# Degree sums in four 32-column groups, joined by a selector matmul

**Profiler page.** How to read it: one execution, slowest core, us unless ns; L and a number is a source line. 1 busy time by engine, 2 the same in 40 slices (tenths; PEclk the granted TensorE clock), 3 DMA queues, 4 the chain that set the end, 5 groups by cost and what they waited for, 6 DMA issues and landing times.

```text
span 653.4 us, 7300 instructions
## 1 busy us (share of the span) xinstructions
PE 564.2 (86%) x2966; PEld 223.4 (34%) x2966; DVE 564.2 (86%) x307; ACT 29.7 (5%) x51; POOL 1.1 (0%) x9
## 2 busy tenths in 40 slices
PE   3799999999886998779897798878979689999896
PEld 3744443332221322223222232222322126366564
DVE  6899999969899697996989969797897969899796
ACT  5510000000000000000000000000000002000000
POOL 0000000000000000000000000000000000000000
PEclk9699999999999999999999999999999999999999
DMA  8999999999999999999999999999999999999992
GB/s 344 430 424 428 427 429 427 427 431 427 427 430 428 428 427 431 427 427 431 426 428 429 430 427 426 432 424 430 430 427 427 428 429 426 428 428 424 427 417 106
DMA packets 21503, 272.92 MB, mean 418 GB/s; under 512 B 2672, under 2 KB 2928, under 8 KB 4720
## 3 DMA queue, kind: packets, MB, share of 16 engines
q1 hardware_dynamic: 19872, 270.54, 97.5%
q10 hardware_dynamic: 1616, 2.16, 0.9%
HBM read 270.60 MB, written 2.10 MB: 417 GB/s over the span
## 4 chain that ended last, share of the span: by engine, by line
DMA 62%; PE 33%; DVE 2%; ACT 1%; issue 1%; SPq 0%; DVEq 0%
DMA ring<-adj 56%; PE agg L492 23%; PE deg L500 6%; DMA ring<-adj_parts 5%; PE p_mm L454 2%; DMA proj<-x 1%; DVE proj L291 1%; PE h_tr L466 1%; PE p_mm L466 1%; DVE var L298 0%; DVE neg_mean L288 0%; ACT h_t L216 0%; PE x_tr L440 0%; DVE tmp_sb L360 0%; DVE proj L309 0%
## 5 line engine op out<-in xcount | busy, mean ns | idle before, releaser
L492 PE MATMUL agg<-ring,proj 128*64 128x512 f32 x1792 | 398.8, 595 | 56.8 <-DMA ring<-adj 54.6
L333 DVE TENSOR_TENSOR acc<-acc,ring 128x2048 f32<-128x2048 f32 x143 | 327.8, 2292 | 45.2 <-DMA ring<-adj 39.8
L492 PEld LDWEIGHTS agg<-ring,proj 128*64 128x64 f32 x1792 | 128.6, 137 | 322.0 <-issue 222.6
L333 DVE TENSOR_TENSOR lead<-lead,ring 128x2048 f32<-128x2048 f32 x50 | 114.6, 2292 | 23.7 <-DMA ring<-adj 17.0
L500 PE MATMUL deg<-ring,ones 128*64 128x512 f32 (+1 forms) x296 | 59.7, 543 | 8.8 <-DMA ring<-adj 7.5
L500 PEld LDWEIGHTS deg<-ring,ones 128*64 128x64 f32 x296 | 21.5, 137 | 44.7 <-issue 38.5
L492 PE MATMUL agg<-ring,x_t 128*64 128x256 f32 x256 | 28.8, 380 | 3.2 <-DMA ring<-adj_parts 2.4
L492 PE MATMUL agg<-ring,proj_more 128*64 128x256 f32 x256 | 29.2, 380 | 0.9 <-DMA ring<-adj_parts 0.9
L250 ACT COPY agg_sb<-agg 128x512 f32<-128x512 f32 (+1 forms) x9 | 4.8, 539 | 543.8 <-PE agg L492 543.8
L360 DVE RECIPROCAL tmp_sb<-tmp_sb 128x512 f32<-128x512 f32 (+1 forms) x9 | 27.0, 2998 | 0.3
L492 PEld LDWEIGHTS agg<-ring,x_t 128*64 128x64 f32 x256 | 19.0, 137 | 13.4 <-issue 5.0
(11 more groups left out here) (54 smaller groups left out, 110.8 us busy)
## 6 DMA issues: line engine op xcount, KB each, us to landing
ring<-adj SPq DMA_DIRECT2D x112, 2048.0 KB, 31.3
ring<-adj_parts SPq DMA_DIRECT2D x12, 2048.0 KB, 31.1
ring<-adj_parts SPq DMA_DIRECT2D x7, 1024.0 KB, 32.9
proj<-x SPq DMA_DIRECT2D x4, 512.0 KB, 5.9
out<-x_t ACTq DMA_DIRECT2D x7, 256.0 KB, 9.5
ring<-adj_parts SPq DMA_DIRECT2D x1, 512.0 KB, 31.1
ring<-adj_parts SPq DMA_DIRECT2D x2, 256.0 KB, 27.5
out<-x_t ACTq DMA_DIRECT2D x2, 128.0 KB, 4.7
```

What stands on the lines that cost most here:

```text
L333: nc.vector.tensor_tensor(to[:, :], so_far[:, :], piece(j), ALU.add).then_inc(pieces_added, grown)
L492: last = nc.tensor.matmul(agg[half * D:(half + 1) * D, 0:width], weights(first + t), at[:, t, half, :], start=(first + t == 0), stop=(firs ...
```

**Starting point.**

- median of three runs (lowest, highest): 654.95 us (654.92, 655.35)
- the profiled execution: its time, its span: 655.2 us, 653.4 us
- PE (TensorE matmul) busy: 564.2 us, 86%
- DVE (VectorE) busy: 564.2 us, 86%
- ACT (ScalarE) busy: 29.7 us, 5%
- HBM read: 270.60 MB
- degree matmuls (L500) busy: 59.7 us from `ring`, 17.4 us from `acc`

**Reference program.**

```python
h = jnp.maximum(_layernorm(x, axis=-1), 0.0)
deg = jnp.sum(adj, axis=1, keepdims=True)
nb_agg = adj @ h / jnp.maximum(deg, 1.0)
out = x + relu(jnp.concatenate([h, nb_agg], axis=1) @ W.T)
```

**Modification.** The degree sums go to a bank of their own, `quarters` (formerly `x_tr[1]`), in four column groups of 32: even and odd tiles of each half of the rows have their own group. ScalarE copies the bank to `quarters_sb`, and one matmul with the 128 x 128 selector `pick` adds the two groups of each half and spreads the sums over the 64 partitions of each half in `deg`. VectorE's `finish` waits for that (`deg_ready`). The last two quarter pieces and the folded quarter of `lead` are still summed in two groups of 64 (`degrees_on`), straight into `deg` on top of the selector's result. The chunk loop is peeled by one more chunk, so that the selector matmul follows the second chunk of the next group. `proj_more` becomes smaller and `x_t` keeps more of the last projections, which makes room for the new tiles.

```diff
--- before.py
+++ after.py
@@ -55,15 +55,19 @@
         def sem(name):
             return ctx.enter_context(nc.semaphore(name))
 
+
+        KEPT = 5 * C
         ring = sb("ring", [P, RING * PIECE])
         acc = sb("acc", [P, PIECE])
         lead = sb("lead", [P, PIECE])
         proj = sb("proj", [P, NT * D])
-        proj_more = sb("proj_more", [P, NT * D // 2])
+        proj_more = sb("proj_more", [P, NT * D - KEPT])
         h_t = sb("h_t", [P, NT * D])
         x_t = sb("x_t", [P, NT * D])
         agg_sb = sb("agg_sb", [P, C])
         tmp_sb = sb("tmp_sb", [P, C])
+        quarters_sb = sb("quarters_sb", [P, C])
+        pick = sb("pick", [P, P])
         ident = sb("ident", [P, P])
         ones = sb("ones", [P, D])
         w1 = sb("w1", [P, P])
@@ -77,12 +81,9 @@
 
         xh = proj
         sq = acc
-
-        HALF = NT * D // 2
-
         def proj_last(tile):
             at = tile * D
-            return x_t[:, at:at + D] if at < HALF else proj_more[:, at - HALF:at - HALF + D]
+            return x_t[:, at:at + D] if at < KEPT else proj_more[:, at - KEPT:at - KEPT + D]
 
         agg = bank("agg")
         deg = bank("deg")
@@ -92,6 +93,9 @@
         x_banks = [x_tr, [agg, deg]]
         p2_banks = [h_tr, p_mm]
         root = x_tr[0]
+
+        quarters = x_tr[1]
+        Q = P // 4
 
         x_landed = [sem(f"x_landed{c}") for c in range(CH)]
         w_landed = sem("w_landed")
@@ -117,6 +121,9 @@
         pieces_added = sem("pieces_added")
         acc_read = sem("acc_read")
         finished = sem("finished")
+        pick_zeroed = sem("pick_zeroed")
+        quarters_read = sem("quarters_read")
+        deg_ready = sem("deg_ready")
         root_ready = sem("root_ready")
         agg_read = sem("agg_read")
         finish_chain = sem("finish_chain")
@@ -184,9 +191,15 @@
             nc.gpsimd.memset(w2[:, :], 0.0).then_inc(w_zeroed, 1)
             nc.gpsimd.memset(ones[:, :], 1.0).then_inc(finished, 1)
             nc.gpsimd.memset(ident[:, :], 0.0).then_inc(ident_zeroed, 1)
+            nc.gpsimd.memset(pick[:, :], 0.0).then_inc(pick_zeroed, 1)
             pool.wait_ge(ident_zeroed, 1)
             nc.gpsimd.affine_select(out=ident[:, :], in_=ident[:, :], compare_op=ALU.not_equal, fill=1.0, base=0,
                                     pattern=[[-1, P]], channel_multiplier=1).then_inc(consts_ready, 1)
+
+            pool.wait_ge(pick_zeroed, 1)
+            for i in range(4):
+                pool.wait_ge(consts_ready, i + 1)
+                nc.gpsimd.memset(pick[i * Q:i * Q + 1, i // 2 * D:(i // 2 + 1) * D], 1.0).then_inc(consts_ready, 1)
 
         @block.scalar
         def _(act):
@@ -248,22 +261,33 @@
             def copy_aggregate(used, n, width):
                 act.wait_ge(pieces_used, used)
                 nc.scalar.copy(agg_sb[:, 0:width], agg[:, 0:width]).then_inc(agg_read, 1)
-                act.wait_ge(finished, n + 2)
+
+            def copy_quarters(n, width):
+                act.wait_ge(acc_read, n + 2)
+                nc.scalar.copy(quarters_sb[:, 0:width], quarters[:, 0:width]).then_inc(quarters_read, 1)
 
             with act.Fori(0, LAST - 1) as g:
                 copy_aggregate(g * NP + NP, g, C)
+                copy_quarters(g, C)
+                act.wait_ge(finished, g + 2)
                 act.dma_start(out[g], x_t[:, bass.ts(g, C)]).then_inc(out_stored, 16)
             act.wait_ge(out_stored, 16 * (LAST - 1))
             for f in range(CH * BPC):
                 act.wait_ge(projected_last, f + 1)
                 at = f * C
-                dst = x_t[:, at:at + C] if at < HALF else proj_more[:, at - HALF:at - HALF + C]
+                dst = x_t[:, at:at + C] if at < KEPT else proj_more[:, at - KEPT:at - KEPT + C]
                 nc.scalar.copy(dst, p2_banks[f // 2 % 2][f % 2][:, :]).then_inc(proj_last_ready, 1)
             copy_aggregate(WHOLE, LAST - 1, C)
+            copy_quarters(LAST - 1, C)
+            act.wait_ge(finished, LAST + 1)
             act.dma_start(out[LAST - 1], x_t[:, (LAST - 1) * C:LAST * C]).then_inc(out_stored, 16)
             copy_aggregate(WHOLE + RING, LAST, PC)
+            copy_quarters(LAST, PC)
+            act.wait_ge(finished, LAST + 2)
             act.dma_start(out[LAST][:, 0:PC], x_t[:, LAST * C:LAST * C + PC]).then_inc(out_stored, 16)
+            copy_quarters(LAST + 1, PC)
             copy_aggregate(WHOLE + 2 * RING, LAST + 1, PC)
+            act.wait_ge(finished, LAST + 3)
             act.dma_start(out[LAST][:, PC:C], x_t[:, LAST * C + PC:NG * C]).then_inc(out_stored, 16)
             act.wait_ge(out_stored, 16 * (LAST + PARTS))
 
@@ -354,7 +378,7 @@
 
             def finish(n, width, columns):
                 tmp, here = tmp_sb[:, 0:width], x_t[:, columns]
-                dve.wait_ge(acc_read, n + 2)
+                dve.wait_ge(deg_ready, n + 1)
                 nc.vector.tensor_scalar(tmp, deg[:, 0:width], 1.0, None, ALU.max).then_inc(finish_chain, 1)
                 dve.wait_ge(finish_chain, n * STEPS + 1)
                 nc.vector.reciprocal(tmp, tmp).then_inc(finish_chain, 1)
@@ -431,7 +455,7 @@
 
         @block.tensor
         def _(pe):
-            pe.wait_ge(consts_ready, 1)
+            pe.wait_ge(consts_ready, 5)
 
             def transposes(c, src, banks, done):
                 for b in range(BPC):
@@ -494,11 +518,26 @@
                 return last
 
             def degrees(src, tiles, width, first=False, final=False):
+
+                at = src.rearrange("p (t h c) -> p t h c", t=tiles, h=2)
+                for t in range(tiles):
+                    for half in range(2):
+                        i = 2 * half + t % 2
+                        last = nc.tensor.matmul(quarters[i * Q:(i + 1) * Q, 0:width], ones[:, 0:Q], at[:, t, half, :],
+                                                start=(first and t < 2), stop=(final and t >= tiles - 2))
+                return last
+
+            def add_quarters(n, width):
+                pe.wait_ge(quarters_read, n + 1)
+                return nc.tensor.matmul(deg[:, 0:width], pick[:, :], quarters_sb[:, 0:width], start=True, stop=True)
+
+            def degrees_on(src, tiles, width):
+
                 at = src.rearrange("p (t h c) -> p t h c", t=tiles, h=2)
                 for t in range(tiles):
                     for half in range(2):
                         last = nc.tensor.matmul(deg[half * D:(half + 1) * D, 0:width], ones[:, :], at[:, t, half, :],
-                                                start=(first and t == 0), stop=(final and t == tiles - 1))
+                                                start=False, stop=True, skip_group_check=True)
                 return last
 
             def proj_whole(tile):
@@ -520,14 +559,17 @@
                                  stop=True).then_inc(root_ready, 1)
                 degrees(acc[:, :], tiles, width, final=True).then_inc(acc_read, 1)
 
-            whole_chunk(0, 0)
+            for k in range(2):
+                whole_chunk(0, k)
             with pe.Fori(0, LAST - 1) as g:
-                for k in range(1, NCH):
+                for k in range(2, NCH):
                     whole_chunk(g, k)
                 pe.wait_ge(agg_read, g + 1)
                 whole_chunk(g + 1, 0)
                 close(g * NP + NP, C, TP, bass.ts(g, C))
-            for k in range(1, NCH):
+                whole_chunk(g + 1, 1)
+                add_quarters(g, C).then_inc(deg_ready, 1)
+            for k in range(2, NCH):
                 whole_chunk(LAST - 1, k)
                 if k == DIRECT[-1]:
                     project_last()
@@ -545,6 +587,8 @@
                 last.then_inc(pieces_used, S)
                 if m == 0:
                     close(WHOLE, C, TP, slice((LAST - 1) * C, LAST * C))
+                if m == 1:
+                    add_quarters(LAST - 1, C).then_inc(deg_ready, 1)
             pe.wait_ge(agg_read, LAST + 1)
 
             for i, (at, width) in enumerate(TAIL):
@@ -557,18 +601,20 @@
                     pe.wait_ge(finished, LAST + 2)
                     degrees(src[:, PIECE:2 * PIECE], TL, PC, first=True)
                 if width < PIECE // 2:
+                    degrees_on(src, tiles, PC)
                     if i == len(TAIL) - 1:
-                        degrees(src, tiles, PC)
                         pe.wait_ge(pieces_added, FOLDED)
-                        degrees(lead[:, 0:PIECE // 4], TL // 4, PC, final=True).then_inc(acc_read, 1)
-                    else:
-                        degrees(src, tiles, PC)
+                        degrees_on(lead[:, 0:PIECE // 4], TL // 4, PC).then_inc(deg_ready, 1)
                 last = aggregate(src, tiles, at * TL // PIECE, proj_last, PC)
                 if i == 0:
                     close(WHOLE + RING, PC, TL, slice(LAST * C, LAST * C + PC))
+                if i == 1:
+                    add_quarters(LAST, PC).then_inc(deg_ready, 1)
+                if at == (CLOSED + 1) * PIECE:
+                    add_quarters(LAST + 1, PC)
```

(2 more changed lines are left out.)

**Forecast.** Bound by the adjacency stream, with TensorE setting the end after 623.27 us: 2.6 us freed, less selector (0.4 to 0.6) and shape changes (0.9), gives some 1.2 us; 0.9 us taken off, forecast 654.1 us, range 653.4 to 655.4.

**Outcome.** Change in run time: -0.15%.

The changed kernel takes 654.30 us (median of 22 runs, 653.84 to 654.67) against 655.06 us for the kernel before (median of 22, 654.58 to 657.38). The ratio is 0.9985, with a 95% interval of 0.9979 to 0.9991: faster by 0.15%, 0.76 us by the medians, and within 0.2%. The two profiled executions differ by about 1 us: 654.14 us and a span of 652.3 us, against 655.2 and 653.4.

What follows compares the result with a forecast made beforehand.

Steps and rivals of the forecast that it cites:

- Work saved during the stream counts for nothing: Seven earlier groups: TensorE time saved there only lengthens waits for data, since DMA stays full until the last slice.
- Four groups overlap where two alternated, and the sums halve: Three degree sums after 623.27 us, 5.4 us together: four column groups of 32 overlap, freeing about 2.6 us.
- The selector and the shape changes take back 1.3 to 1.5 us: TensorE's last stretch: added selector matmul costs 0.4 to 0.6 us, six new column-shape changes about 0.9 us.
- The selector's result reaches VectorE in time: Before the last stretch: the selector result should reach VectorE while it is still adding pieces.
- The fold on VectorE is a ceiling of 1.4 us: Kernel end: fold ends at 645.57 us, so the divisor starts hardly before 646.25 instead of 647.62; gain at most 1.4 us.
- the chain after 623 us: Last stretch: the chain of waits runs on TensorE from 623.27 us without another DMA, so savings there can count.
- The forecast's 1.2 us for TensorE: Last stretch: TensorE's net gain, about 2.6 us freed less the selector and six shape changes.
- The step from 1.2 us to the 0.9 us of the forecast: Whole kernel: TensorE gains some 1.2 us, under a ceiling of 1.4 us, yet 0.9 us is taken off.
- The way in which it would be slower: Last stretch: groups don't overlap, nothing saved, selector and shape changes add about 1.5 us, near 656.4 us; slower chance 0.11.

**Why the prediction was right.**

The forecast was 654.1 us, a gain of 0.9 us within 0.2%; measured were 654.30 us, 0.76 us less than before by the medians. In the traces the divisor's first step, with which VectorE's last `finish` begins, starts 1.02 us earlier. The main cause is the one the prediction named: three degree sums of the last 512 rows, on the TensorE chain that sets the end, went from 1.95 + 1.73 + 1.73 = 5.41 us to 1.07 + 1.00 + 1.00 = 3.07 us. With the sums of these rows alone put back the kernel took 655.27 us (655.21 for the kernel before beside it); with these alone changed it took 654.18 us.

*Work saved during the stream counts for nothing.* Right. With only the earlier sums changed, TensorE was busy 13.7 us less and the time stayed (ratio 0.9999); the DMA engines are full until the last slice either way.

*Four groups overlap where two alternated, and the sums halve.* Right: with all matmuls of these sums in one group of 32, a sum took 3.57 us and the kernel 661.58 us; with two of the old sums in one group of 64, the last of the three took 3.45 us. So one, two and four groups take about 3.5, 1.73 and 1.00 us for 16 instructions. The Trainium skill, page "TensorE: Matmul & The Clock Gate", section "Part 3: Packing small matmuls — row/col tiling", says that small matmuls placed in different tiles of the array run concurrently; the trace agrees, 3.57 / 1.00 = 3.6 times for four groups of float32.

*The selector and the shape changes take back 1.3 to 1.5 us.* Right. The selector took 0.63 us (forecast 0.4 to 0.6). Six changes of column shape were priced at 0.15 us each, 0.9 us together. The lines of the chain of waits before that this is read against, with the last degree sum that is needed below:

```profile
630.39 8.63 PE agg L492 x80
...
646.71 0.89 PE deg L500 x8
```

Aggregation that follows a sum of 32 columns or the selector takes 0.15 us more: 40 instructions went from 4.47 to 1.88 + 2.74 us, and 80 from 8.63 to 8.78 us where TensorE had no wait in them (all sums in one group of 32). A sum carries about 0.13 us: with all three sums put into one stretch its 48 instructions took 2.73 us where 16 took 1.00, which is 0.054 us an instruction and 0.13 us besides. Six changes so come to some 0.84 us, and three of them are why the sums fell by 2.34 us and not by half of 5.41. The Trainium skill, page "TensorEngine Tiling (Array Packing)", section "Key Properties", says that changing the tiling mode drains TensorE; the trace agrees in that on this stretch the weight loads stand still for 0.33 to 0.41 us at each change between 32, 64 and 128 columns, and not between the sums and the aggregation of the kernel before, which are both 64 wide.

*The selector's result reaches VectorE in time.* Right for the seven whole groups, where VectorE never waited for it. Before the `finish` of the first 512 rows of the last group it waited 0.17 us in the profiled execution, and 1.12 to 1.20 us in that of five experiments.

*The fold on VectorE is a ceiling of 1.4 us.* It exists but was not what held the changed kernel: TensorE reached the folded quarter at 645.95 us, 0.36 us after the fold. With 2.5 us of the sums left out it waited there, and the time fell only to 653.88 us.

*What the sum missed: TensorE meets the stream again.* The prediction took the chain after 623 us to be free of the stream. But the DMA engines are full until the last slice, which begins at 637 us, and piece 12 of the last 512 rows (of pieces 0 to 15) lands near 636 us. Before, VectorE took it up as it landed:

```profile
635.95 1.23 DVE L425 TENSOR_TENSOR lead<-ring 128x1024 f32<-128x1024 f32 x1 [0.20 <-DMA ring<-adj_parts]
```

TensorE ran late: it began aggregating this piece near 639.03 - 16/80 x 8.63 = 637.30 us, 1.35 us after VectorE. The shorter sums of pieces 7 and 8 wiped out that lateness: after, TensorE starts on the piece at 636.00 us, as it lands. Its weight loads wait 0.40 us there, of which about 0.17 us shows on the chain: these 80 aggregation instructions took 8.95 us, and 8.78 us in that kernel with one group of 32, where TensorE came too late to wait. From piece 12 on the new path is not shorter but longer: 646.58 - 636.00 = 10.58 us to the end of the last degree sum, against 647.60 - 637.30 = 10.30 us, since the selector (0.63 us), a shape change (0.15 us) and the start behind the wait (some 0.2 us) outweigh the third sum (0.73 us). So TensorE starts on the piece 1.30 us earlier and then takes 0.28 us longer, which is the 1.02 us.

The forecast's 1.2 us for TensorE was a sound sum without the wait, which took 0.17 us of it. The step from 1.2 us to the 0.9 us of the forecast names no cause, so that it came so near to the medians' 0.76 us is in part luck. Had the first two sums saved more, little of it would have counted: with both left out, 2.07 us less work, the kernel took 654.03 us, 0.27 us less than with them.

*The way in which it would be slower* was priced wrongly. It assumed that without overlap a sum of 32 columns would stay at 1.7 us, and gave 656.4 us. But 1.7 us already was two groups overlapping; without any overlap the sums take 3.6 us and the kernel 661.58.

**What to carry to other kernels.**

In a kernel bound by a stream, work taken off an engine counts in full only behind the last landing that the chain waits for. Find that landing in the trace: what is saved ahead of it is worth the engine's lateness there and no more (here 1.30 us), and a step added behind it, as the selector here, costs its full 0.63 us. When narrow matmuls are packed into column groups, price each form by how many groups it keeps busy, and keep neighbours in different groups: two matmuls of a group in a row cost next to nothing here, six in a row cost most of the overlap. Moving the root product and part of the aggregation away from between that landing and the end of the degree sums, with the first half of the last piece given from VectorE to TensorE, gained another 1 us (653.30 us).

**What the runs showed of the hardware.**

I had expected TensorE to lose the overlap as soon as neighbours in the program share a column group. It does not: with four instructions of a group in a row the sum still took 1.02 us; with all three sums in one stretch and twelve in a row, the stretch took 7.98 us in place of 2.73. At the seam between two groups there, instructions of the next group started at 640.02 and 640.26 us between those of the old one at 640.01 and 640.23 us, so they start ahead of their order in the program. The Trainium skill, page "TensorE: Matmul & The Clock Gate", section "The mechanism" of Part 3, says that matmuls start strictly in program order; the trace of this kernel differs, and the trace decides.
